# A channel matrix times the tokens once per image in two groups of heads, stacked through device memory

### What does this kernel compute?

```
pooled = x.reshape(Bb, Cc, n, K, n, K).sum(axis=(3, 5))        # 12 channels, 14 x 14 tokens
h = einsum('bcij,ce->bije', pooled, channel_weights)           # 192 wide
q, k, v = split(layernorm(h) @ W_attn.T + b_attn)              # 12 heads of 16
att = where(causal, maximum(q * scale @ k, 0), 0)              # ReLU attention, no softmax
h = h + att @ v
h = h + ffn(layernorm(h))     # 6 class tokens go to gated pairs of "atoms", 190 to gelu MLP 192-768-192
```

### What does the change do?

G is made once per image: two matmuls, one for each of two groups of six heads, with 16 rows per head instead of 64 (a head's four copies of the rows no longer come from the matrix). One copy on ScalarE and one subtraction on VectorE give high and low parts; two writes bring them to device memory and two reads, which repeat the rows for the two halves of the partitions, bring them back as the stack that the scores contract over. The token columns get two transposed forms (j = 0 and 1) with the parts of p placed for that stack. The G products now take a turn in the order of the shared products, and those go alternately to m_ps and g_ps. Offsets of the early stages move ahead by 10 to 15 slots, the ring of x grows from 6 to 7, h2's from 3 to 4. ScalarE's patch sums write back in place. The matrices of the heads are made with far fewer setup matmuls. Part of the class tokens' weights goes to memory that is free at the end.

```diff
-RING = 6
+RING = 7
-S0_RING, S1_RING, H2_RING, GELU_RING = 10, 5, 3, 4
+S0_RING, S1_RING, H2_RING, GELU_RING = 10, 5, 4, 4
-HALVE, SUM = -38, -35
-U_SLOT, UT_SLOT, W_SLOT, VAR_SLOT, PN_SLOT, PT_SLOT = -19, -18, -16, -15, -14, -12
-H2_SLOTS, STAT2_SLOT = (26, 28), 32
-XHAT_SLOTS, XT_SLOTS = (32, 33), (37, 39)
+HALVE, SUM = -52, -49
+U_SLOT, UT_SLOT, W_SLOT, VAR_SLOT, PN_SLOT, PT_SLOT = -32, -32, -30, -29, -27, -24
+H2_SLOTS, STAT2_SLOT = (27, 28), 32
+XHAT_SLOTS, XT_SLOTS = (32, 33), (37, 40)
-FC2_SLOTS = (46, 48, 53, 56)
+FC2_SLOTS = (46, 48, 54, 56)
-G_LEAD = 3
-HEADS_SLOT, A_SLOT, WEIGHTS_SLOT = -30, -23, -14
+G_SLOT, G_OUT_SLOT, G_IN_SLOT = -17, -15, -9
+G_MEM = 4
+HEADS_SLOT, A_SLOT, WEIGHTS_SLOT = -44, -37, -28
...
+    if image_at(s, G_SLOT) is not None:
+        turns.append(("g", image_at(s, G_SLOT)))
...
-M_BEFORE = dict(zip(M_ORDER[1:], M_ORDER))
+M_BEFORE = dict(zip(M_ORDER[2:], M_ORDER))
+M_BANK = {turn: i % 2 for i, turn in enumerate(M_ORDER)}
...
-        p_tok = sb("p_tok", [TP, NT, 8, 16], F16)
+        p_tok = sb("p_tok", [TP, NT, 2, 8, 16], F16)
-        g_hi = sb("g_hi", [128, 2, 2 * TOK], F16)
-        g_stack = sb("g_stack", [128, 3, 2 * TOK], F16)
+        g_parts = sb("g_parts", [128, 2, 2, 2 * TOK], F16)
+        g_stack = sb("g_stack", [128, 2, PAIRS * TOK], F16)
+        g_mem = nc.dram_tensor("g_mem", (G_MEM, 2, 2 * HD, PAIRS, TOK), F16).ap()
...
+            def write_g(b):
+                sp.wait_ge(g_split, b + 1)
+                wait(sp, g_in[b % 2], 16 * 2 * (b // 2 - G_MEM // 2 + 1))
+                for t in range(2):
+                    dst = g_mem[b % G_MEM, t, :, :, :].rearrange("r (q o) n -> q r (o n)", o=2)
+                    sp.dma_start(dst, g_parts[0:96, b % 2, t, :]).then_inc(g_out[b % 2], 16)
+
+            def read_g(b):
+                sp.wait_ge(g_out[b % 2], 16 * 2 * (b // 2 + 1))
+                wait(sp, k1_full, QUADS * (b - 1))
+                for t in range(2):
+                    src = g_mem[b % G_MEM, t, :, :, :].rearrange("r p n -> r (p n)")
+                    sp.dma_start(g_stack[64 * t:64 * t + 64, b % 2, :],
+                                 src.unsqueeze(0).broadcast_to([2, 2 * HD, PAIRS * TOK])).then_inc(g_in[b % 2], 16)
...
-                n = half_at(s, SUM)
-                if n is not None and n + RING < NHALF:
-                    load_x(n + RING)
+                b = image_at(s, G_IN_SLOT)
+                if b is not None:
+                    read_g(b)
+                b = image_at(s, G_OUT_SLOT)
+                if b is not None:
+                    write_g(b)
+                for late in (0, 1):
+                    n = half_at(s - late, SUM)
+                    if n is not None and by_act(n) == late and n + RING < NHALF:
+                        load_x(n + RING)
...
-                    ins = a.activation(unused[:, c, :], x_ring[:, n % RING, c * PIX:(c + 1) * PIX], ACT.Copy,
+                    pixels = x_ring[:, n % RING, c * PIX:(c + 1) * PIX]
+                    ins = a.activation(pixels, pixels, ACT.Copy,
...
-            def g_product(u):
-                wait(pe, g_split, u)
-                if u == 0:
+            def g_product(b):
+                if b == 0:
                     pe.wait_ge(setup_v, A_DONE)
-                b = 2 * u // PAIRS
                 pe.wait_ge(p_stack_set, ((b + 1) * TOK - 1) // BT + 1)
                 c = b % IMGS * TOK
-                for j in range(2):
-                    pair = (2 * u + j) % PAIRS
-                    ins = mm(g_ps[:, j * TOK:(j + 1) * TOK], a_stack[:, pair * 128:(pair + 1) * 128], p_stack[:, 0, c:c + TOK])
+                for o in range(2):
+                    ins = mm(turn_ps("g", b)[:, o * TOK:(o + 1) * TOK], a_stack[:, o * 128:(o + 1) * 128], p_stack[:, 0, c:c + TOK])
                 ins.then_inc(g_full, 1)
...
             def scores_k0(s):
-                c = s // PAIRS % IMGS * TOK
-                pe.wait_ge(g_split, s // 2 + 1)
+                b = s // PAIRS
+                c = b % IMGS * TOK
+                pe.wait_ge(g_in[b % 2], 16 * 2 * (b // 2 + 1))
...
             def p_columns(b):
                 pe.wait_ge(p_tok_set, b + 1)
-                for k in range(NT):
-                    ins = nc.tensor.transpose(m_ps16[:, k * TP:(k + 1) * TP],
-                                              p_tok[:, k, :, :].rearrange("p a c -> p (a c)"), ident16[:, :])
+                for j in range(2):
+                    for k in range(NT):
+                        ins = nc.tensor.transpose(turn_ps16("pt", b)[:, j * BT + k * TP:j * BT + (k + 1) * TP],
+                                                  p_tok[:, k, j, :, :].rearrange("p a c -> p (a c)"), ident16[:, :])
...
-            def split_g(u):
-                dve.wait_ge(g_hi_set, u + 1)
-                wait(dve, k1_full, u - 2)
-                v.scalar_tensor_tensor(g_stack[:, u % 3, :], g_hi[:, u % 2, :], neg_lo[:, 0:1],
-                                       g_ps[:, 0:2 * TOK], ALU.mult, ALU.add).then_inc(g_split, 1)
+            def split_g(b):
+                dve.wait_ge(g_hi_set, b + 1)
+                v.tensor_tensor(g_parts[:, b % 2, 1, :], turn_ps("g", b)[:, 0:2 * TOK], g_parts[:, b % 2, 0, :],
+                                ALU.subtract).then_inc(g_split, 1)
```

More of the change, by code:

```diff
@@ L39 @@
 NQUAD = NIMG * QUADS
-NU = SLOTS // 2
 MT = HID // 128
@@ L216, in vit_tower_kernel, with turn_ps, turn_ps16 @@
         m_ps = bank("m_ps")
-        m_ps16 = m_ps[:, :].bitcast(F16)
+        m_banks = [m_ps, g_ps]
+        def turn_ps(what, n):
+            return m_banks[M_BANK[what, n]]
+        def turn_ps16(what, n):
+            return turn_ps(what, n)[:, :].bitcast(F16)
         ident16 = sb("ident16", [128, 128], F16)
@@ L289, in vit_tower_kernel @@
         st0_flat = st0[:, :, :].rearrange("p a n -> p (a n)")
[L290 to L293, removed]
+        mq_t = st0_flat[:, 0:256].rearrange("p (o c) -> p o c", o=2)
+        mk_diag = st0_flat[:, 256:256 + EMB]
+        own_head = st0_flat[:, 448:448 + EMB]
+        b_attn = st0_flat[0:1, 640:640 + 3 * EMB]
+        setup16 = gelu32[:, :, :].rearrange("p a n -> p (a n)").bitcast(F16)
         x_flat = x_ring[:, :, :].rearrange("p r n -> p (r n)")
@@ L298, in vit_tower_kernel @@
         a_out_early = sb("a_out_early", [128, MT // 2, NATOM * EMB], F32)
-        a_out_late = sb("a_out_late", [128, MT // 2, NATOM * EMB], F32)
+        a_out_late = [x_flat[:, 2 * NATOM * HID:2 * NATOM * HID + NATOM * EMB],
+                      p_stack[:, :, :].rearrange("p j t -> p (j t)").bitcast(F32)[:, 0:NATOM * EMB],
+                      u_stack[:, :].bitcast(F32)[:, 0:NATOM * EMB]]
         cx = sb("cx", [128, NCLS, EMB], F32)
@@ L348, in vit_tower_kernel @@
         g_split = sem("g_split")
+        g_out = [sem("g_out0"), sem("g_out1")]
+        g_in = [sem("g_in0"), sem("g_in1")]
         scores_full = sem("scores_full")
@@ L377, in vit_tower_kernel @@
         cls_w_in = sem("cls_w_in")
+        late_in = sem("late_in")
         gate_in = sem("gate_in")
@@ L392, in vit_tower_kernel @@
         CH_BANKS = (g_ps, k1_ps)
-        ATTN = 6
-        CONSTS = 5
+        ATTN = 7
+        CONSTS = 4
         WEIGHTS = 9
-        HEADS_DONE, A_DONE = 20, 26
+        HEADS_DONE, A_DONE = 20, 23
         block = ctx.enter_context(nc.Block())
@@ L465, in _ @@
                     sp.dma_start(gate_w, d["gate"].partition_broadcast(128).rearrange("p (n e) -> p n e", e=EMB)).then_inc(gate_in, 16)
+                if s == first_slot(NBLK - 1) + H2_SLOTS[1] + 3:
+                    sp.wait_ge(h2_full, 2 * NBLK)
+                    for i in range(MT // 2):
+                        rows = slice(HID // 2 + 128 * i, HID // 2 + 128 * i + 128)
+                        sp.dma_start(a_out_late[i], d["a_out_t"][rows, :]).then_inc(late_in, 16)
                 if s == first_slot(NBLK - 1) + SUM + 2 * HPB:
@@ L510, in normal_p @@
                                 ALU.mult).then_inc(pn_set, 1)
-                copies = pn[:, :, :].unsqueeze(2).broadcast_to([TP, NT, 4, NCH])
+                copies = pn[:, :, :].unsqueeze(2).broadcast_to([TP, NT, 2, NCH])
                 pool.wait_ge(pn_set, b + 1)
                 wait(pool, pt_full, b)
-                p.tensor_copy(p_tok[:, :, 0:8:2, 0:NCH], copies).then_inc(p_hi_set, 1)
+                for j in range(2):
+                    ins = p.tensor_copy(p_tok[:, :, j, j:8:4, 0:NCH], copies)
+                ins.then_inc(p_hi_set, 1)
                 pool.wait_ge(p_hi_set, b + 1)
-                p.tensor_tensor(p_tok[:, :, 1:8:2, 0:NCH], copies,
-                                p_tok[:, :, 0:1, 0:NCH].broadcast_to([TP, NT, 4, NCH]),
-                                ALU.subtract).then_inc(p_tok_set, 1)
+                for j in range(2):
+                    ins = p.tensor_tensor(p_tok[:, :, j, j + 2:8:4, 0:NCH], copies,
+                                          p_tok[:, :, 0, 0:1, 0:NCH].broadcast_to([TP, NT, 2, NCH]), ALU.subtract)
```

(118 more changed lines are left out.)

59 lines of the change are left out of this document (26 added, 33 removed).

### What did one profiled run look like?

One profiled execution on the slowest core, in us unless ns is written; L12 is line 12 of the kernel. 1 busy time (PEld: TensorE's weight loads), 2 busy tenths in 40 slices (PEclk: granted clock), 3 DMA queues, 4 the chain that ended last, 5 costly groups with the idle time before them and its releaser, 6 DMA issues.

```text
span 1509.5 us, 49039 instructions
## 1 busy us (share of the span) xinstructions
PE 1378.4 (91%) x17854; PEld 1050.7 (70%) x17854; DVE 1277.4 (85%) x2751; ACT 1150.5 (76%) x3152; POOL 1090.7 (72%) x1132
## 2 busy tenths in 40 slices
PE   7177999999999999999999999999999999999998
PEld 3145677777777777777777777777777777777687
DVE  2889998999989989989899998998998989987422
ACT  1257888878888888888887888888888888886531
POOL 3565978878878888787887877888878788753410
PEclk9988999999999999999999999999999999999999
DMA  7677676777777777777777777776777767751100
GB/s 257 266 294 257 232 255 224 260 249 247 245 251 247 261 239 243 266 250 260 230 250 248 245 253 241 260 264 232 245 254 254 266 227 256 249 170 40 54 22 16
DMA packets 89893, 342.70 MB, mean 227 GB/s; under 512 B 9898, under 2 KB 37560, under 8 KB 89337
## 3 DMA queue, kind: packets, MB, share of 16 engines
q1 hardware_dynamic: 89656, 339.56, 66.7%
HBM read 318.48 MB, written 19.86 MB: 224 GB/s over the span
## 4 chain that ended last, share of the span: by engine, by line
PE 52%; DVE 19%; ACT 13%; issue 13%; POOL 2%; DMA 1%; DVEq 0%; ACTq 0%; SPq 0%; POOLq 0%
PE f_ps L705 23%; PE y_ps L705 11%; PE s_ps L705 6%; DVE st L1055 5%; DVE g_stack L1049 4%; PE g_ps L705 4%; DVE pooled L1081 3%; PE k_ps L705 3%; ACT unused L587 2%; DVE st L1061 2%; ACT gelu L574 2%; PE m_ps L705 2%; ACT xhat L671 2%; ACT hid L575 2%; ACT p_stack L653 2%
## 5 line engine op out<-in xcount | busy, mean ns | idle before, releaser
L484 POOL TENSOR_TENSOR x_ring<-x_ring 128x768 f32<-128x768 f32 x294 | 533.0, 1818 | 41.3 <-DMA x_ring<-in_x 40.8
L1055 DVE SCALAR_TENSOR_TENSOR st<-s_ps,mask_k 128x392 f32<-128x392 f32 x768 | 424.8, 553 | 37.3 <-PE s_ps L705 36.5
L537 POOL TENSOR_TENSOR hid<-gelu,hid 128x512 f16<-128x512 f32 x294 | 339.4, 1162 | 43.7 <-ACT hid L575 43.6
L705 PE MATMUL f_ps<-w_hi,hid 128*128 128x192 f16 x2352 | 322.7, 246 | 0.4 <-issue 0.4
L705 PE MATMUL f_ps<-w_lo,hid 128*128 128x192 f16 x1176 | 289.2, 246 | 0.0
L566 ACT ACTIVATE g_hi<-g_ps 128x392 f16<-128x392 f32 x384 | 190.2, 495 | 116.8 <-PE g_ps L705 115.2
L1081 DVE TENSOR_REDUCE pooled<-x_ring 128x6 f32<-128x768 f32 x294 | 275.4, 939 | 2.9 <-POOL x_ring L484 2.8
L1049 DVE SCALAR_TENSOR_TENSOR g_stack<-g_hi,neg_lo,g_ps 128x392 f16<-128x392 f16 x384 | 234.5, 611 | 34.0 <-ACT g_hi L566 33.2
L705 PE MATMUL s_ps<-g_stack,p_stack 128*128 128x196 f16 x1536 | 253.8, 251 | 10.1 <-DVE st L1055 9.2
L587 ACT ACTIVATE unused<-x_ring 128x256 f16<-128x256 f32 x588 | 236.4, 409 | 3.7 <-DMA x_ring<-in_x 3.7
L705 PE MATMUL f_ps<-x_hi,w_hi 128*128 128x512 f16 x588 | 224.3, 381 | 5.8 <-ACT hid L575 3.3
(11 more groups left out here) (176 smaller groups left out, 2283.5 us busy)
## 6 DMA issues: line engine op xcount, KB each, us to landing
x_ring<-in_x SPq DMA_DIRECT2D x392, 768.0 KB, 5.8
out<-o_tok SPq DMA_DIRECT2D x49, 384.0 KB, 7.3
x_ring<-in_a_in_t SPq DMA_DIRECT2D x2, 1440.0 KB, 12.4
cx<-xhat SPq DMA_DIRECT2D x124, 4.5 KB
ch<-h_tok SPq DMA_DIRECT2D x124, 4.5 KB
a_out_early<-in_a_out_t SPq DMA_DIRECT2D x1, 1440.0 KB, 19.5
a_out_late<-in_a_out_t SPq DMA_DIRECT2D x1, 1440.0 KB, 20.7
y_t<-in_gate SPq DMA_DIRECT2D x1, 1152.0 KB, 5.7
```

The source lines that it names most:

```text
L484: p.tensor_tensor(w[:, :, 0:PIX // 2], w[:, :, 0:PIX // 2], w[:, :, PIX // 2:PIX], ALU.add).then_inc(x_halved, 1)
L537: p.tensor_tensor(hid[:, b % 2, 1, m, :], gelu32[:, n % GELU_RING, :], hid[:, b % 2, 0, m, :], ALU.subtract).then_inc(hid_set, 1)
L705: return nc.tensor.matmul(o, lhs_t, rhs, start=start, stop=stop)
L1055: v.scalar_tensor_tensor(st0[:, s % S0_RING, :], s_ps[s % 2][:, 0:2 * TOK], 0.0, mask_k0[:, :], ALU.max, ALU.mult).then_inc(relu0_set, 1)
```

### What were the times without the change?

| | us |
|---|---|
| median of 3 runs | 1510.22 (1510.08 to 1511.28) |
| the profiled execution, its own time | 1511.36 |
| its span in the profile | 1509.5 |
| TensorE matmuls busy | 1378.4 (91% of the span) |
| TensorE weight loads busy | 1050.7 (70%) |
| VectorE busy | 1277.4 (85%) |
| ScalarE busy | 1150.5 (76%) |
| GpSimd busy | 1090.7 (72%) |
| DMA queue of the program | 66.7% of 16 engines' time, 339.56 MB |

### Faster or slower?

The edit cost 41.5% of the run time.

The kernel takes 2137.88 us after the change (2136.89 to 2138.75, 4 runs) against 1510.75 us (1510.08 to 1515.43, 4 runs) before: a ratio of 1.4146, 95% interval 1.4129 to 1.4164. The change costs 627 us. The profiled execution of after took 2138.01 us, its span is 2135.9 us.

A forecast was written before the change was run, and what follows sets the result against it. TensorE was taken to set the pace: 1510 us less 68 us of its work and 49 us of waiting, plus 18 us of fill, gave 1411 us; with some 9 us for new waits the forecast was 1420 us, range 1388 to 1460 us.

The forecast's parts named there:

- the new traffic: Transfers of G: grow by 0.45 MB per image, 58 MB in all, 17 per cent more bytes in less time.
- 9 us for new waits: Some 9 us added to the 1411 us sum, because transfers grow by 0.45 MB per image.
- The prediction's strongest way to a slower kernel: DMA share near 0.94, reads of g or x late, TensorE waits at image starts: about 1535 us; slower had 0.11.
- 768 products less 512: TensorE's channel-matrix products: 768 matmuls cut to 256, so two thirds of 130.9 us busy, 87 us, go.
- The second transpose: Token columns transposed twice instead of once: about 19 us more of TensorE.
- The wait of 49.3 us for VectorE's split: TensorE's idle time before the products goes nearly whole, as products are made 17 slots early in shared banks: 49 us less.
- The longer fill: Before the first scores, seven more halves of x, 5.5 MB at 297 GB/s: about 18 us, part regained by shorter setup.
- The sum of the terms: Whole kernel: 1510 - 68 - 49 + 18 = 1411 us, before some 9 us for new waits.

### Why was the prediction wrong?

**Main cause.** The time goes to the transfers that bring G (the channel matrix times the tokens) back from device memory: each read was written with the two copies as its outer dimension and used only two of the sixteen DMA engines. With the reads alone cut into transfers of 32 rows the kernel took 1540.79 us instead of 2137.88 us; cut into just as many transfers by columns, so that the outer dimension stayed two, it took 2152.15 us. The writes, with an outer dimension of three, add the same on a smaller scale: with the writes alone in transfers of 32 rows it took 2008.07 us, with reads and writes 1490.28 us. The trace counts the engines: a load of x updates its semaphore 16 times, a read of G twice as it lands and a write three times; in the kernel with both spread, each of them 16 times.

**How it costs 600 us.** The trace has 234 ns as the median of a packet of 6144 bytes of x, 95 ns for one of 2352 bytes (a row of a read) and 38 ns for one of 784 bytes (of a write). An estimate from these for an engine that carries a part of all three: x 8 x 3.06 packets per image, 5.7 us; reads 128 / 2 packets, 6.1 us; writes 192 / 3 packets, 2.4 us. That is 14.2 us of the 15.3 us from one image's read to the next; with the mean share at 0.57, the fourteen engines without reads are then busy for about half of it. With everything spread the sum would be about 7.0 us per engine by medians (measured, with the rows of the output, 0.90 of a period of 10.1 us, 9.1 us; so medians put it low). No view shows one engine alone: that the reads and two parts of a write fall on the same two engines is assumed in the estimate, not shown. Loads of x suffer as well, since each uses all sixteen: their landing went from 5.8 to 10.7 us, and GpSimd waited 742.5 us for them, 40.8 us before.

**The step that failed.** The prediction took the new traffic as bytes: 58 MB or 17 per cent more, which would put the DMA engines' mean share of 0.75 near 0.94, and allowed 9 us for new waits. Sixteen engines were assumed where the code gave two and three. The mean share didn't rise; it fell to 0.57, with two engines close to full by the estimate above, and in place of the 9 us TensorE waited 532.5 us for G. The prediction's strongest way to a slower kernel was right in its place (reads of G and loads of x come late, TensorE waits at image starts) and had 1535 us for it; it was short by 600 us for the same reason.

**What was right.** 768 products less 512: expected 87 us less of TensorE, measured 130.9 to 44.6 us where the transfers are spread, 86 us. The second transpose: expected 19 us, measured 17.2 + 14.9 - 19.3 = 13 us there. The wait of 49.3 us for VectorE's split did go. The longer fill, priced at 18 us, was mis-sized: the first scores start at 74.5 us before, at 79.1 us after the change and at 71.1 us with both kinds of transfer spread (the times behind the durations in each line are the first and the last start); what the shorter setup gave back of it isn't known apart.

```profile
L705 PE MATMUL s_ps<-g_stack,p_stack x1536: 244/248/373, 74.5 to 1394.2; 128*128 128x196 f16 x192
```

```profile
L744 PE MATMUL s_ps<-g_stack,p_stack x1536: 244/248/373, 79.1 to 2020.2; 128*128 128x196 f16 x192
```

```profile
L746 PE MATMUL s_ps<-g_stack,p_stack x1536: 244/248/373, 71.1 to 1369.4; 128*128 128x196 f16 x192
```

The sum of the terms, 1411 us, came close for a kernel whose transfers have room: with transfers spread and half of x left out it took 1417.1 us. Part of that is luck: without the 18 us of fill, of which the first scores show at most 4.6 us, the sum would be 1393 us, and that kernel moves less than the one that was forecast.

**The second error.** Even with all transfers of G spread, the kernel took 1490.28 us, 70 us above the forecast: there the DMA engines were busy 0.90 of the time between 400 and 800 us at 301 GB/s, and TensorE waited 73.1 us for G. The 9 us allowed for new waits would have been wrong without the narrow transfers too. At a share of 0.90 the chain of write and read did not always land in time: with half the bytes of x, at a share of 0.65, the wait of the weight loads was 8.5 instead of 84.3 us and the time 1417.1 us.

**What it was not.** The order of the one queue, where a read's wait for its write holds back the next write: with the next write put ahead, the queue's waits for a write's landing fell from 409.3 to 2.6 us and the kernel still took 2269.31 us; with the order kept and the reads alone spread it took 1540.79 us. The number or size of transfers: cut by columns into as many of the same size, the reads gave 2152.15 us. The trip through device memory as such: with both spread, an image's six writes were in 6.8 us after the first was issued and its four reads 7.5 us (medians), against 14.0 us and 12.9 us for two and two after the change.

### What carries over to other kernels?

Before a new transfer is priced in bytes, read the outermost dimension of both its sides: here a broadcast of two copies, and a rearrangement that puts a dimension of three in front, narrowed it to that many engines, and one transfer per copy, with 32 rows in front, undid that. A mean DMA share can hide it: a low share beside long waits for DMA, with stretches at one or two tenths of the engines, was its sign here (0.57, 532.5 us). When a pipeline gains a round trip through memory, ask what share of DMA time is free at the rate hoped for; here at 0.90 used the trip often came late, at 0.65 hardly ever (39 waits of TensorE for it and 2).

### What did the runs show of the hardware?

The updates of a transfer's semaphore tell how many engines it used: 16 for a load of x, two at landing for a read of G with an outer dimension of two, three for a write with one of three, and one more for each of these two kinds some 0.4 us after its issue. Where a transfer shares its semaphore with others, the profile's time to landing can mislead: 1.9 us for one of six spread writes, where all six took 13.1 us.

Narrow transfers slowed wide ones: the same 768 KB loads of x landed in a median of 5.8 us before, 10.7 us beside narrow reads and writes, and 7.2 us beside the same bytes in spread ones.

Splitting small transfers further paid here, since it spread them: six writes of 24.5 KB with 32 rows each, in place of two of 73.5 KB with an outer dimension of three, took the kernel from 1540.79 to 1490.28 us, although each write has its own issue of some 0.42 us (median) in the queue.
